# A three-stage transformer layer: attention of fp32r pairs against attention in float32 by pairs of heads

### What is the reference?

```python
def attention(q_in, kv_in, wq, wk, wv, wr, causal):     # 16 heads of 64
    q, k, v = q_in @ wq, kv_in @ wk, kv_in @ wv         # 256 -> 1024, split into heads
    s = (q @ k.T) / 8 - (50 * strictly_upper if causal else 0)
    return softmax(s) @ v @ wr                          # 1024 -> 256

x = x + attention(norm(x), norm(x), Wq, Wk, Wv, Wr, True)
x = x + attention(norm(x), ctx, w_q, w_k, w_v, w_o, False)
n = norm(x)
h = swiglu(n @ w1.T)
x = x + swiglu(n @ w_in.T) @ w_out.T + sum(gate[:, e] * (h @ w2[e].T) for e in range(8))
```

### What was edited?

- q, k, v, pT and oT are plain float32, copied out of PSUM by one instruction of ScalarE or VectorE each (`copies`). Scores, weighted values and output projection are single float32 matmuls. Scores and weighted values take a pair of heads in turn: one head in the upper 64 rows of the array and one in the lower (scores), or in the upper and lower 64 output rows (weighted values).
- The weights of the output projections (wr, xr) are loaded into buffers of their own and used without a split.
- Probabilities, minima and sums have three buffers, pT and oT two. Of the 16 sums of probabilities, 12 are made by VectorE and 4 by ScalarE's accumulator.
- The stage has four buffers; each weight's remainder is made in two halves, wq l and wk l also their rounded part; GpSimd rounds seven pieces itself. There are still 12 slots, otherwise assigned.
- All eight PSUM banks form one pool with a fixed assignment by unit (BANK), and the orders of all engines are new. The second sequence of x is loaded from ScalarE's queue.
- The gate is computed from negated logits, with its sums by ScalarE's accumulator and its ranks before the exponentials.

```diff
-STAGES = 3
-RING = 5
-WARM = (6, 1, 4)
-
-
-PIECES = ["wq l", "wk l", "wq u", "wk u", "wv l", "wv u", "wr l", "wr u", "ctx", "xk l", "xk u", "xv l", "xv u",
-          "xq l", "xq u", "xr l", "xr u", "w1 a", "w1 b", "win a", "win b", "w2 0l", "w2 0u", "wout", "w2 1l",
-          "w2 1u", "w2 2l", "w2 2u", "w2 3l", "w2 3u"]
-WEIGHTS = [n for n in PIECES if n != "ctx"]
-FIRST = 5
-
-SLOT = {n: i for i, n in enumerate(WEIGHTS[:12])}
-REUSES = {"xq l": "wq l", "xq u": "wq u", "xr l": "wk l", "xr u": "wk u", "w1 a": "wv l", "w1 b": "wv u",
-          "win a": "wr l", "win b": "wr u", "w2 0l": "xv l", "w2 0u": "xv u", "w2 1l": "xk l", "w2 1u": "xk u",
-          "w2 2l": "xq l", "w2 2u": "xq u", "wout": "xr l", "w2 3l": "w1 a", "w2 3u": "w1 b"}
-for _new, _old in REUSES.items():
-    SLOT[_new] = SLOT[_old]
+HALVES = 2
+STAGES = 4
+BANKS = 8
 SLOTS = 12
+
+
...
+DIRECT = {"wr l": 0, "wr u": 1, "xr l": 0, "xr u": 1}
+DEPTH = 3
...
+PROJECTED = [0, 2, 1, 3, 4, 5, 6, 7]
...
+NORMS_POOL = ["0 1", "2 1", "1 0", "1 1", "3 1", "4 1", "4 0", "5 1", "5 0", "6 0", "7 0"]
+NORMS_DVE = ["0 0", "2 0", "3 0", "6 1", "7 1"]
+SUMS_DVE = ["0 0", "0 1", "1 0", "1 1", "3 1", "3 0", "4 1", "4 0", "5 1", "5 0", "6 1", "6 0"]
...
+SPLIT = ["wq l", "wk l"]
...
-        q = pair_sb("q", [P, PAIRS, GT])
-        kz = pair_sb("kz", [P, PAIRS, 2, GT])
-        v = pair_sb("v", [P, T, INNER])
-        prob = sb("prob", [P, 2, NB, P])
-        pT = pair_sb("pT", [P, NB, P])
-        oT = pair_sb("oT", [P, HP, P])
+        q, k = sb("q", [P, PAIRS, GT]), sb("k", [P, PAIRS, GT])
+        v = sb("v", [P, T, INNER])
+        prob = sb("prob", [P, DEPTH, NB, P])
+        pT = sb("pT", [P, 2, 2, HP, P])
+        oT = sb("oT", [P, 2, HP, P])
+        direct = sb("direct", [P, 1 + max(DIRECT.values()), PIECE])
+        hid = pair_sb("hid", [P, PAIRS, GT])
+        ff = sb("ff", [P, 2, 2, HID])
...
+        def copy_target(name):
+
+            kind, *a = name.split()
+            a = [int(i) for i in a]
+            src = bank(name)
+            if kind in "qk":
+                return ((q if kind == "q" else k)[:, 2 * a[1]:2 * a[1] + 2, :], src.rearrange("p (i t) -> p i t", i=2),
+                        -SCALE if kind == "q" else 1.0)
+            if kind == "v":
+                return v[:, a[1], a[2] * HC:(a[2] + 1) * HC], src, 1.0
+            if kind == "o":
+                return flat(oT[:, a[0] % 2, :, :]), src, 1.0
+            assert kind == "p"
+            return flat(pT[:, a[0] % 2, a[1], :, :]), src, 1.0
...
+        def copies(eng, who, *names):
+            for name in names:
+                dst, src, scale = copy_target(name)
+                wait_mm(eng, name)
+                if who == "act":
+                    i = nc.scalar.activation(dst, src, ACT.Copy, scale=scale)
+                elif scale == 1.0:
+                    i = nc.vector.tensor_copy(dst, src)
+                else:
+                    i = nc.vector.tensor_scalar(dst, src, scale, None, ALU.mult)
+                i.then_inc(unit_free[who], 1)
...
         def wait_piece(eng, name):
 
-            who = "dve" if name in LO["dve"] else "pool"
-            eng.wait_ge(w_lo[who], LO[who].index(name) + 1)
+            if name in DIRECT:
+                eng.wait_ge(direct_in[name], 16)
+                return
+            for who, order in (("dve", LO_DVE), ("pool", LO_POOL)):
...
+            def load(name):
+                if name in DIRECT:
+                    old = [n for n in PROJECTS if n[0] < name[0] and DIRECT[n] == DIRECT[name]]
+                    if old:
+                        sp.wait_ge(proj_mm, max(PROJECTED.index(s) for s in PROJECTS[old[0]]) + 1)
+                    sp.dma_start(direct[:, DIRECT[name], :], weights[WEIGHTS.index(name)]).then_inc(direct_in[name], 16)
+                    return
+                piece = name.split("/")[0]
+                if before_in_stage(piece) and not name.endswith("/1"):
+                    wait_piece(sp, before_in_stage(piece)[-1])
+                src = ctxT if piece == "ctx" else weights[WEIGHTS.index(piece)]
+                dst, src = columns(name, staged(piece), src)
+                sp.dma_start(dst, src).then_inc(second_in if name in SECOND_LOADS else stage_in[STAGE[piece]], 16)
+
...
             def exps(s, h):
-                act.wait_ge(min_done, 2 * s + h + 1)
+                act.wait_ge(min_done, MINIMA.index(f"{s} {h}") + 1)
                 if s < 2:
-                    wait_piece(act, PIECES[STAGES + s])
-                else:
-                    wait_mm(act, f"p {s - 2} {h}")
+                    wait_piece(act, [n for n in STAGE if STAGE[n] == STAGES + s][-1])
+                elif s >= DEPTH:
+                    wait_mm(act, f"p {s - DEPTH} {h}")
+                summed = f"{s} {h}" not in SUMS_DVE
                 for i in range(HP):
                     n = h * HP + i
-                    e = nc.scalar.activation(prob[:, s % 2, n, :], psS[:, h, i * P:(i + 1) * P], ACT.Exp,
-                                             bias=nmin[:, s % 2, n:n + 1], scale=-1.0, accum_out=psums[:, s % 2, n:n + 1])
+                    e = nc.scalar.activation(prob[:, s % DEPTH, n, :], bank(f"S {s} {h}")[:, i * P:(i + 1) * P], ACT.Exp,
+                                             bias=nmin[:, s % DEPTH, n:n + 1], scale=-1.0,
+                                             accum_out=psums[:, s % DEPTH, n:n + 1] if summed else None)
                 e.then_inc(exp_done, 1)
...
             def reciprocals(s, h):
-                dve.wait_ge(exp_done, 2 * s + h + 1)
+                wait_exp(dve, s, h)
+                if s >= DEPTH:
+                    wait_normalised(dve, s - DEPTH, h)
                 r = slice(h * HP, (h + 1) * HP)
-                nc.vector.reciprocal(rsum[:, s % 2, r], psums[:, s % 2, r]).then_inc(recip_done, 1)
+                if f"{s} {h}" in SUMS_DVE:
+                    link(nc.vector.tensor_reduce(psums[:, s % DEPTH, r], prob[:, s % DEPTH, r, :], AX.X, ALU.add))
+                    linked()
+                nc.vector.reciprocal(rsum[:, s % DEPTH, r], psums[:, s % DEPTH, r]).then_inc(recip_done, 1)
...
-                wait_piece(pe, piece)
+                wait_piece(pe, f"{piece}/{c % 2}" if piece in SPLIT else piece)
...
-            def scores(s, c):
+            def scores(s):
 
                 layer, b, g = s // 4, s % 4 // 2, s % 2
-                wait_unit(pe, f"q {layer} {2 * g + c}")
-                wait_unit(pe, f"k {layer} {2 * g + c}")
-                if s:
-                    pe.wait_ge(exp_done, 2 * s - 1 + c)
-                for j in range(2):
-                    i = g * HP + 2 * c + j
-                    mm = product(psS[:, c, j * 2 * P:(j + 1) * 2 * P], [t[:, i, tok(b)] for t in q],
-                                 [t[:, i, :, tok(b)] for t in kz], True, True, skip_group_check=True)
-                mm.then_inc(s_mm, 1)
+                for c in range(2):
+                    wait_unit(pe, f"q {layer} {2 * g + c}")
+                    wait_unit(pe, f"k {layer} {2 * g + c}")
+                    wait_bank(pe, f"S {s} {c}")
+                for i in range(HP):
+                    for h in range(2):
+                        mm = nc.tensor.matmul(bank(f"S {s} {h}")[:, i * P:(i + 1) * P], q[head_rows[h], g * HP + i, tok(b)],
+                                              k[head_rows[h], g * HP + i, tok(b)], start=True, stop=True)
+                        if i == HP - 1:
+                            mm.then_inc(s_mm, 1)
 
             def prob_transposes(s, c):
                 name = f"p {s} {c}"
                 wait_normalised(pe, s, c)
                 wait_bank(pe, name)
                 for i in range(HP):
-                    mm = nc.tensor.transpose(bank(name)[:, i * P:(i + 1) * P], prob[:, s % 2, c * HP + i, :], ident[:])
+                    mm = nc.tensor.transpose(bank(name)[:, i * P:(i + 1) * P], prob[:, s % DEPTH, c * HP + i, :], ident[:])
                 mm.then_inc(unit_mm, 1)
 
-            def weighted_values(s, c):
+            def weighted_values(s):
 
                 layer, b, g = s // 4, s % 4 // 2, s % 2
-                name = f"o {s} {c}"
                 wait_unit(pe, f"v {layer} {b} {g}")
-                wait_unit(pe, f"p {s} {c}")
-                wait_bank(pe, name)
-                for j in range(2):
-                    i = 2 * c + j
-                    col = slice((g * HP + i) * P, (g * HP + i + 1) * P)
-                    mm = product(bank(name)[:, j * 2 * P:(j + 1) * 2 * P], [t[:, b, col] for t in v],
-                                 [t[:, 2 * i:2 * i + 2, :] for t in pT], True, True, skip_group_check=True)
+                for c in range(2):
+                    wait_unit(pe, f"p {s} {c}")
+                wait_bank(pe, f"o {s}")
+                for i in range(HP):
+                    for h in range(2):
+                        head = 2 * (g * HP + i) + h
```

(171 more changed lines are left out.)

930 lines of the change are left out of this document (448 added, 482 removed), and 27 rows, old and new, of tables (BANK, FREED_DVE, HI_PIECES, LO_POOL).

### Where does the old version spend its time?

The page is one execution under the profiler, slowest core; times in us unless marked ns, Lnnn a source line. Parts: engine busy times, 40 slices in busy tenths (PEclk is TensorE's granted clock), DMA queues, the critical chain, the costliest instruction groups (busy, mean ns, idle before and its releaser), DMA issues. The chain is left out here.

```text
span 164.0 us, 2495 instructions; the slowest of 8 cores (160.5 to 164.0 us)
## 1 busy us (share of the span) xinstructions
PE 134.8 (82%) x822; PEld 119.9 (73%) x822; DVE 132.4 (81%) x294; ACT 88.1 (54%) x244; POOL 75.8 (46%) x59
## 2 busy tenths in 40 slices
PE   4504999999997899389965987689945999999993
PEld 4404999987997899168954976578835888788883
DVE  1289779899999979997699999987887675957643
ACT  3003189899999958442675689588371103122010
POOL 3792039955224805792286695169832120500000
PEclk9999999999999999969997899879998799999999
DMA  5992750550000054347325316300364040000000
GB/s 77 209 314 103 213 171 8 175 147 2 0 4 0 0 199 189 130 144 240 128 71 189 130 29 229 128 4 1 127 256 128 4 128 0 0 32 0 6 0 32
DMA packets 5197, 16.17 MB, mean 99 GB/s; under 512 B 832, under 2 KB 1344, under 8 KB 5184
## 3 DMA queue, kind: packets, MB, share of 16 engines
q1 hardware_dynamic: 5184, 16.01, 31.1%
HBM read 15.74 MB, written 0.26 MB: 98 GB/s over the span
## 5 line engine op out<-in xcount | busy, mean ns | idle before, releaser
L318 POOL TENSOR_TENSOR slots_lo<-stage,slots_hi 128x1024 fp32r<-128x1024 f32 x19 | 47.0, 2486 | 27.0 <-ACT slots_hi L307 25.7
L309 DVE CAST slots_hi<-stage 128x1024 fp32r<-128x1024 f32 x13 | 23.0, 1771 | 3.1 <-DMA stage<-weights 3.1
L429 ACT ACTIVATE prob<-psS,nmin 128x128 f32<-128x128 f32 x64 | 22.6, 366 | 4.4 <-DVE nmin L540 3.9
L326 POOL TENSOR_TENSOR prob<-prob,rsum 128x512 f32<-128x512 f32 x11 | 11.5, 1041 | 17.5 <-DVE rsum L547 17.5
L249 ACT ACTIVATE q_hi<-psU 128x512 fp32r<-128x512 f32 x12 | 7.2, 598 | 21.4 <-PE psU L931 15.6
L186 PE MATMUL psU<-slots_lo,q_hi 128*128 128x512 f32 (+1 forms) x40 | 15.5, 387 | 0.0
L307 ACT ACTIVATE slots_hi<-stage 128x1024 fp32r<-128x1024 f32 x14 | 14.7, 1056 | 0.8 <-PE psA L188 0.5
L187 PE MATMUL psU<-slots_hi,q_hi 128*128 128x512 f32 (+1 forms) x40 | 14.8, 370 | 0.0
L188 PE MATMUL psU<-slots_hi,q_lo 128*128 128x512 f32 (+1 forms) x40 | 14.8, 370 | 0.0
L257 DVE TENSOR_TENSOR oT_lo<-psU,oT_hi 64x256 fp32r<-64x256 f32 x32 | 13.4, 419 | 1.6 <-ACT oT_hi L246 1.2
L186 PE MATMUL psU<-zT_lo,slots_hi 128*128 128x256 f32 x48 | 14.5, 301 | 0.0
(11 more groups left out here) (122 smaller groups left out, 429.9 us busy)
## 6 DMA issues: line engine op xcount, KB each, us to landing
stage<-weights SPq DMA_DIRECT2D x27, 512.0 KB, 3.8
prob<-weights SPq DMA_DIRECT2D x2, 512.0 KB, 10.3
xres<-x SPq DMA_DIRECT2D x2, 128.0 KB, 3.2
stage<-ctxT SPq DMA_DIRECT2D x1, 256.0 KB, 2.5
out<-xres SPq DMA_DIRECT2D x2, 128.0 KB, 1.7
graw<-wgate SPq DMA_DIRECT2D x1, 10.0 KB, 3.3
gbias<-bgate SPq DMA_DIRECT2D x1, 5.0 KB, 4.0
```

The lines of the kernel that those rows point to most:

```text
L309: i = nc.vector.tensor_copy(dst, staged(name))
L318: e.tensor_tensor(lo, staged(name), hi.bitcast(F32), ALU.subtract).then_inc(w_lo[who], 1)
L326: e.tensor_tensor(pr, pr, rsum[:, s % 2, r].unsqueeze(2).broadcast_to([P, HP, P]), ALU.mult).then_inc(prob_done[who], 1)
L429: e = nc.scalar.activation(prob[:, s % 2, n, :], psS[:, h, i * P:(i + 1) * P], ACT.Exp, bias=nmin[:, s % 2, n:n + 1], scale=-1.0, accum_ou ...
```

### How fast was the old version?

| | before |
|---|---|
| time, median of 3 runs | 166.73 us (166.01 to 166.87) |
| span of the profiled execution, its slowest core | 164.0 us |
| spans of its 8 cores | 160.5 to 164.0 us |
| TensorE (PE) busy | 134.8 us, 82% |
| VectorE (DVE) busy | 132.4 us, 81% |
| ScalarE (ACT) busy | 88.1 us, 54% |
| GpSimd (POOL) busy | 75.8 us, 46% |
| DMA | 16.17 MB, mean 99 GB/s |

### Faster or slower?

Faster: a run takes 17.8% less time than it did.

| | before | after |
|---|---|---|
| time | 166.73 us | 137.1 us: 0.822 [0.818, 0.827] of before |
| span of the profiled execution, its slowest core | 164.0 us | 135.4 us |
| VectorE busy | 132.4 us | 90.7 us |
| TensorE busy | 134.8 us, 82% of the span | 123.0 us, 91% of the span |

The change gains 29.6 us.

A forecast was written before the change was run, and what follows sets the result against it. The prediction took VectorE and ScalarE, which feed TensorE, to bound the attention stages. Of 28 us leaving VectorE 21 reach the end, plus 2 from the start: 166.7 - 23 = 143.7, given as 143 us, between 132 and 154.

The forecast's parts named there:

- main term: Attention stages: with remainders of q, k, v, probabilities and outputs gone, VectorE loses about 28 us net, 21 reaching the end.
- that of the 28 us that leave VectorE, 21 reach the end: Attention stages: 46 us of remainders go, 18 us of copies and sums come; 21 count, since TensorE comes next.
- The start, forecast at 2 us: Kernel start: about 2 us saved by loading x's second sequence through another queue and converting the first weights in halves.
- the wrong case: TensorE in attention: scores, weighted values and projections cost 14 + 14 + 14 = 42 us against 36, six more.
- some eight fewer if the two heads of a pair overlap: TensorE in attention: the alternative to six us more, some eight us fewer if a pair's two heads overlap.
- The estimate that a float32 matmul costs 0.22 us for 128 columns: Attention products on TensorE: a float32 matmul of 128 columns takes 0.22 us at full speed, against 0.39 at the start.
- the rival case: Attention products on TensorE: 0.39 us a float32 matmul at full speed too, 75 us in all, kernel 183 us; slower: 0.08.

### Why was the prediction right in direction and range, and wrong in its main term?

The kernel went from 166.73 to 137.1 us; 143 was forecast, between 132 and 154. The reasons were not those forecast.

**Main cause of the measured outcome.** TensorE waits less and has less to do: over the profiled spans (164.0 and 135.4 us) its idle time fell from 29.2 to 12.4 us and its busy time from 134.8 to 123.0. Three places share the 29.6 us. With TensorE's first weight product, the first hidden product of the feed-forward block and the last product as marks, the start gives 7.7 us, the attention stages 14.6 (98.9 to 84.3 us) and the feed-forward block 6.4; these sum to 28.7, and the profiled spans differ by 28.6. Some 2.5 of the 6.4 us belong to attention, whose last 12 products stood behind the second mark in the kernel before and stand ahead of it now.

Inside the attention stages single changes give the parts. Taking the remainders alone out of the kernel before makes the stages 4.7 us shorter (94.2 us, whole kernel -5.8). Undoing the overlap of the two heads alone in the new kernel makes them 6.3 longer (whole kernel +6.1), and going back to two buffers of probabilities 2.7 longer (+3.0). That is 13.7 us, near the stages' 14.6. It is one way to add them up and not a split that is shown: the first part was measured in the old order and the other two in the new one, and remainders put back into the new kernel cost 23.6 us, four times the 5.8.

**The step that failed: that of the 28 us that leave VectorE, 21 reach the end.** VectorE did lose what was forecast: its busy time in the attention stages fell from 89.4 to 59.9 us, 29.5. But these stages gave 14.6 us (some 17 with the 12 products) from all changes in them together. And with 37.5 us of remainders taken from the kernel before and nothing else changed, only 5.8 us reached the end. That run still had VectorE write one element for each unit; what it would give in the old order to free a unit by one engine alone, no run shows. The prediction took a busy share, VectorE at 9.79 us of the 10 from 40 to 50, for the bound. In the same 10 us TensorE was busy for 9.69 us with 78 instructions, one in 0.124 us, and the prediction itself used that number as its streaming rate: TensorE was hardly waiting there. Without the remainders VectorE fell to 5.40 us in that stretch, and TensorE did 81 instructions instead of 78. A better guide is the list of TensorE's waits in the kernel before, over the whole run (waiting line, what ended the wait, total us, times, longest):

```profile
PE psU L818 <- DVE z L558: 11.4, 3, 7.4
PE psU L931 <- DVEq L575: 4.0, 1, 4.0
PE psU L872 <- DVE prob L326: 3.7, 3, 1.9
PE psA L810 <- POOL earlier L370: 2.3, 1, 2.3
PE psS L186 <- DVE q_lo L263: 2.1, 2, 1.5
PE psU L186 <- DVE pT_lo L261: 1.6, 3, 0.9
PE psA L186 <- DVE oT_lo L257: 0.6, 2, 0.4
PE psU L186 <- DVE v_lo L261: 0.2, 1, 0.2
```

Waits for remainders (the names in _lo) sum to 2.1 + 1.6 + 0.6 + 0.2 = 4.5 us, near the 5.8 measured. That they come so near is in part luck: without the remainders TensorE still waited 2.3 us at the same products, now for the one-element writes, so that 2.2 us went there; the rest of the 5.8 came from other waits and from 2.7 us less busy time (134.8 to 132.0). The two largest single waits, 7.4 us for the second norm at the start and 4.0 us in the feed-forward block, are near what those two places gave (7.7, and 6.4 less the 2.5).

**Luck in the number.** The main term was too large, since 21 us were forecast for attention stages that gave 14.6 in all. The start, forecast at 2 us, gave 7.7, and the feed-forward block, which had no term, 6.4. These errors cancel in part, and so 143 lies near 137.1. (The sum, 166.7 - 23 = 143.7, rounds to 144.)

**The arrival of weights is a rival that no run isolated.** In the kernel before, the queue of weight transfers stood still for 24.1 us, until VectorE had written the remainder of the context (cT_lo), late in its fixed order:

```profile
SPq L347 <- DVE cT_lo L318: 24.1, 1, 24.1
```

VectorE's next cast of weights, ahead of the second layer's norm, began at 63.01 us. Without the remainders it began at 61.31, after VectorE had idled 0.71 us for the transfer. In the kernel after, the wait for cT_lo is 6.1 us. So a part of what the remainders could give in the old order may have been held back there.

**That ScalarE was the next limit behind VectorE** was tested too, since it stayed busy for 9.80 of 10 us without the remainders. With ScalarE cut from 87 to 72 us as well, the kernel before gained 6.8 us instead of 5.8, with overlapping intervals. It fell as the explanation of the 15 us that were missing from the 21.

**What remainders would cost in the new kernel** is more, 23.6 us when one is put behind each of the 48 copies: 14.4 for the length of the subtractions and 9.2 for the handover of each unit to a second instruction, which stays when the subtractions shrink to one column. A part of it is TensorE's clock: with the remainders back its 630 instructions in the attention stages keep it busy for 88.0 us at a granted clock of 0.87, against 77.7 us at 0.96. With them back, VectorE is as busy in the attention stages as it was before (89.6 us), but the stages take 110.2 us against 98.9. The new order stands on units that one copy sets free, so the remainders' removal counts for more there than alone. How the gain would split in some third order stays open.

**TensorE's own work: the sum had the wrong case.** It counted 42 us in place of 36 for the attention products, six more, and kept "some eight fewer if the two heads of a pair overlap" as an aside. They overlap, though not fully: eight matmuls of 128 columns take 1.09 us (scores) and 1.03 us (weighted values) in turn, and 1.64 and 1.51 us head by head. One of the eight steps of attention takes 3.94 us of TensorE where it took 36 x 0.12 = 4.32, three us fewer in all. The estimate that a float32 matmul costs 0.22 us for 128 columns held: a projection of 256 columns takes 0.455. So the rival case, 0.39 us for such a matmul and 183 us in all, did not come about; the 0.39 us were read from matmuls at the start, in a stretch where the fp32r products of 256 columns also ran at about half of their later rate (0.22 us against 0.12). The Trainium skill says of separate tiles of the array, in "TensorEngine Tiling (Array Packing)", section "Key Properties", that they can load weights and multiply in parallel. The trace agrees, 1.09 against 1.64 us, and shows that here the instructions must also alternate between the tiles.

**The start: right in sign, mis-sized.** Two us were forecast, from a DMA queue and halved conversions; 7.7 came, most of it from something that the prediction did not see. The kernel before zeroed its padded keys on GpSimd from 6.45 to 13.5 us; a cast of VectorE that began in that time took 5.15 us instead of 0.68, the second norm stood behind it, and TensorE idled 7.41 us. Plain keys need no zeros. With four zeroings put back in the new kernel, a norm took 7.31 us instead of 0.4 and the kernel 6.5 us more. The Trainium skill's "SBUF — State Buffer", section "SBUF: two separate sides", tells of a port pair of VectorE and GpSimd that works as an exclusive lock: of a GpSimd instruction and a VectorE instruction in a mode that uses both ports, the one that started first holds the pair for its whole instruction, and the other blocks. The trace agrees in the blocking, 7.31 us against 0.4 (the mode is not seen in it), and goes further: the blocked instruction waited out all the zeroings in a row, not one of 1.8 us.

An earlier start reaches the end only if nothing behind it holds. In the kernel before, moving the zeroing to VectorE brought the first product 2.07 us forward and the end not at all: VectorE then stood 1.06 us for a piece of weights, and the second layer's norm still came at 70.07 us (70.27 before). With the remainders gone too, the same step gave 1.4 us, within overlapping intervals.

**The feed-forward block was left out of the sum**, and gave 6.4 us, or some 4 without the 12 products of attention. Before, VectorE worked through the chain of the gate first and the transposes of the hidden values waited for it:

```profile
116.13 0.17 DVE L584 TENSOR_TENSOR logits<-psU,gbias 128x10 f32<-128x10 f32 x1
...
116.59 1.85 DVE L596 TENSOR_TENSOR logits<-logits,gmax 128x2 f32<-128x2 f32 x1
...
122.05 2.01 DVE L634 SCALAR_TENSOR_TENSOR wse<-rank,probs 128x8 f32<-128x8 f32 x1
```

```profile
124.98 0.66 PE L931 MATMUL psU<-ident,prob 128*128 128x128 f32 x4 [4.02 <-DVEq L575]
```

Two instructions of that chain, on 128x2 and 128x8 elements, take 1.85 and 2.01 us where most of it takes 0.16, and each ends 0.03 us behind a subtraction of weights on GpSimd (118.41 and 124.03 us):

```profile
111.26 7.15 POOL L318 TENSOR_TENSOR slots_lo<-stage,slots_hi 128x1024 fp32r<-128x1024 f32 x3
121.69 2.34 POOL L318 TENSOR_TENSOR slots_lo<-stage,slots_hi 128x1024 fp32r<-128x1024 f32 x1 [3.28 <-ACT slots_hi L307]
```

So this wait, too, is in part VectorE standing behind GpSimd. The new order puts the hidden values ahead of the gate. TensorE is busy for 39.39 of 39.56 us there at a granted clock of 1.00, where it was busy for 41.89 of 45.92 at 0.96. This part was read from the traces only; no run isolated it.

### What carries over to other kernels?

Work taken from a busy engine is worth nearer to the waits that end on it than to its busy time (taken from the old order: 37.5 us busy, 4.5 of waits, 5.8 gained; put back into the new one: 29.7 us busy, 18.8 of waits, 23.6 lost): list what the limiting engine waited for, by releaser, before turning busy time into gain, and compare its instructions' spacing with its bare rate in the stretch in question. In a change with many parts, look for the largest single waits of the old kernel (here 7.4, 4.0 and 3.4 us) and ask which part removes each. A buffer that needs zeroing costs more than the zeroing, if another engine's work stands still meanwhile.

### What did the hardware show that was not expected?

- A VectorE instruction that meets a row of GpSimd zeroings can wait for the rest of the row: 7.31 us for a norm of 0.4 us, 5.15 us for a cast of 0.68. Even one of 128x8 elements took 2.01 us instead of 0.16 and ended with a GpSimd subtraction of weights (read from the trace; no run isolated it).
- For 64-row and 64-column matmuls the order alone decided the overlap: the same 16 instructions take 1.09 us with the heads in turn and 1.64 us head by head.
- The largest wait left in the new kernel costs more than itself. After 4.49 us idle the granted clock is 0.50 (window from 64.38 to 67 us), the lower of its two levels, 1.2 instead of 2.4 GHz, and the same scores are shown at 2.08 us instead of 1.16:

```profile
64.38 2.08 PE L997 MATMUL ps<-k,q 64*128 64x128 f32 x16 [4.49 <-ACT q L301]
```
